# Two graph layers in one block, self-loop terms made per stretch of 250 nodes, denominators turned with the sums

**Trace summary.** The page is one execution under the profiler, slowest core; times in us unless marked ns, Lnnn a source line. Parts: engine busy times, 40 slices in busy tenths (PEclk is TensorE's granted clock), DMA queues, the critical chain, the costliest instruction groups (busy, mean ns, idle before and its releaser), DMA issues. The chain is left out here.

```text
span 2151.6 us, 36565 instructions
## 1 busy us (share of the span) xinstructions
PE 1499.0 (70%) x8215; PEld 1338.0 (62%) x8215; DVE 1413.4 (66%) x4276; ACT 561.7 (26%) x1615; POOL 1579.7 (73%) x1669
## 2 busy tenths in 40 slices
PE   7654444444444444444459999999999999999997
PEld 6553433333333333343358888888888888888886
DVE  4676556556565555565556777777777877777776
ACT  3323223223223223223211232232222222222222
POOL 7577777777777777777547777777777777777775
PEclk8555555555555555555555555555555555555555
DMA  7343333333333333333245565555565555555553
GB/s 162 73 87 74 77 75 75 79 74 74 80 73 74 81 74 73 81 74 72 59 124 150 146 153 149 147 153 148 148 154 150 146 151 151 145 152 150 149 154 83
DMA packets 232223, 241.69 MB, mean 112 GB/s; under 512 B 99244, under 2 KB 205004, under 8 KB 232172
## 3 DMA queue, kind: packets, MB, share of 16 engines
q0 software_dynamic: 66560, 126.07, 25.9%
q1 hardware_dynamic: 154087, 103.22, 19.0%
q10 hardware_dynamic: 11525, 11.88, 1.8%
HBM read 227.04 MB, written 13.96 MB: 112 GB/s over the span
## 5 line engine op out<-in xcount | busy, mean ns | idle before, releaser
L1111 POOL DMA_INDIRECT got<-T,idx x832 | 786.9, 946 | 283.8 <-issue 278.4
L753 POOL DMA_INDIRECT got<-T,idx x800 | 759.4, 949 | 257.8 <-issue 241.5
L872 PE MATMUL bank<-hot,msg 128*100 128x40 f32 x1664 | 323.5, 370 | 533.3 <-DVE msg L983 533.3
L872 PEld LDWEIGHTS bank<-hot,msg 128*100 128x100 f32 x1664 | 292.9, 281 | 552.0 <-DVE msg L983 552.0
L1200 PE MATMUL ps_e<-w_e,attr_t 97*128 97x96 f32 x1664 | 413.9, 430 | 10.5 <-DVE prod_e L1248 8.8
L1200 PEld LDWEIGHTS ps_e<-w_e,attr_t 97*128 97x128 f32 x1664 | 375.8, 331 | 23.7 <-issue 23.0
L1210 PE MATMUL ps_acc<-hot,msg 128*104 128x40 f32 x1664 | 322.6, 369 | 18.9 <-DVE msg L1278 14.2
L1210 PEld LDWEIGHTS ps_acc<-hot,msg 128*104 128x104 f32 x1664 | 308.7, 290 | 40.5 <-DVE msg L1278 40.3
L1244 DVE TENSOR_TENSOR prod<-got,ps_dst 128x384 f32<-128x384 f32 x208 | 115.1, 553 | 209.1 <-DMA got<-T,idx 207.1
L1186 PE MATMUL ps_attr<-cst,attr 128*96 128x128 f32 x832 | 222.4, 423 | 16.0 <-DMA attr<-in_edge_attr_dram 16.0
L951 DVE TENSOR_TENSOR sc_a<-got,bank 128x16 f32<-128x16 f32 x200 | 34.3, 171 | 300.6 <-DMA got<-T,idx 261.6
(11 more groups left out here) (162 smaller groups left out, 1750.4 us busy)
## 6 DMA issues: line engine op xcount, KB each, us to landing
dst_b<-REL SPq DMA_DIRECT2D x416, 120.0 KB
attr<-in_edge_attr_dram SPq DMA_DIRECT2D x208, 192.0 KB, 3.2
got<-T,idx POOLq DMA_INDIRECT x1632
T<-kv ACTq DMA_DIRECT2D x25, 187.5 KB
win<-QT SPq DMA_DIRECT2D x208, 22.5 KB
QT<-q_t ACTq DMA_DIRECT2D x25, 140.6 KB
win<-DT SPq DMA_DIRECT2D x208, 1.9 KB
out_dram<-y ACTq DMA_DIRECT2D x25, 93.8 KB
```

The source lines that it names most:

```text
L753: pool.indirect_dma_start(got[:, g % RING, j, :], None, d.T0, bass.IndirectOffsetOnAxis(ap=s.idx[:, g, j:j + 1], axis=0)).then_inc(gathere ...
L872: ins = pe.matmul(ps_acc[0:ACC0, 0:WIN], msg[:, n % PAR, j, :], hot[:, n % HOTS, j, :], start=(j == 0), stop=(j == QUAD - 1))
L1111: pool.indirect_dma_start(got[:, g % RING, j, :], None, d.T1, bass.IndirectOffsetOnAxis(ap=s.idx[:, g, j:j + 1], axis=0)).then_inc(gathere ...
```

**Timings so far.**

| what | value |
|---|---|
| time, median of 3 runs | 2150.87 us (2149.33 to 2154.01) |
| the profiled execution: own time, span | 2154.29 us, 2151.6 us |
| busy share of the span: GpSimd (POOL), TensorE (PE), VectorE (DVE), ScalarE (ACT) | 73%, 70%, 66%, 26% |
| layer 0 gathers (L753) | 800, busy 759.4 us, mean 949 ns |
| layer 0 loop, stretch 460 to 500 us: POOL, PE, DVE busy | 30.24, 17.82, 23.40 us |
| layer 1 loop, stretch 1500 to 1600 us: POOL, PE, DVE busy | 75.63, 94.08, 75.47 us |
| granted clock of TensorE in both loops | 0.50 |

**Reference program.**

```python
N, E = 6250, 106250            # edges sorted by dst; 6250 of them in the list are self loops
# layer 0: graph attention, 4 heads of 24; it appends a self loop per node of its own
src = concatenate([edge_index[0], loop]); dst = concatenate([edge_index[1], loop])
h = (x @ W).reshape(N, 4, 24)
e = leaky_relu(a_src[src] + a_dst[dst], 0.2)
e = exp(e - segment_max(e, dst)[dst])
out = segment_sum((e / segment_sum(e, dst)[dst])[:, :, None] * h[src], dst)
x = layernorm(x + (ln_g * norm(x + (out + gat_bias) @ proj_W.T + proj_b) + ln_b))
# layer 1: attention with edge features, 8 heads of 12, no added self loops
K, V, Q, Eh = x @ Wk + bk, x @ Wv + bv, x @ Wq + bq, edge_attr @ We + be
score = exp(clip((K[src] * Q[dst] / sqrt(12) * Eh).sum(-1), -5, 5))
out = segment_sum(V[src] * score, dst) / (segment_sum(score, dst) + 1e-6)
x = layernorm(x + out)
```

**Patch.** Layer 1 joins the block of layer 0: its buffers take rooms that are free by then, its gathers wait only for the stores of K and V (`kv_stored`), and only the first load of Q windows waits for the Q store. Layer 0 no longer writes all self-loop terms before its loop. The accumulator is cleared at the start of the kernel, and each turn makes, turns and adds the terms of 250 nodes. The relative offsets are cast and stored before the pre-gathered groups are multiplied. In layer 1 ScalarE copies sums and denominators of a window together, TensorE turns both, and VectorE divides with nodes on the partitions; before, a reciprocal over 8 partitions was spread by a matmul. The K and V copies of ScalarE come ahead of the Q copies.

```diff
+        for k in range(2):                       # scalar, ahead of the loop over pre-gathered groups
+            act.wait_ge(rel_made, k + 1)
+            act.activation(rel_16[:, k, :]..., rel_f[:, k, :]..., ACT.Copy).then_inc(s.rel_16_made, 1)
+        act.wait_ge(s.rel_16_made, 2)
+        act.dma_start(d.REL..., rel_16[:, :, :]).then_inc(s.rel_stored, 16)
         for g in range(RING + 1):
...
-            if g == RING // 2:
-                (the same cast and store)
...
-        dve.memset(s.acc[0][:, z.N:z.NPAD], 0.0).then_inc(s.ones_set, 1)
+        dve.memset(s.acc[0][:, :], 0.0).then_inc(s.ones_set, 1)
...
 def turns(...):
             for k in slots:
+                if with_own and 0 <= k < RING:
+                    own(k, it, at, done)
                 slot(k, it, p, at, rd, lambda c, k=k: has(k + c))
...
     def scalar(act):                             # layer 0
-        act.wait_ge(s.rel_16_made, 2)
         act.wait_ge(prep, 6)
-        act.activation(ps_exp[0:NP, 0:z.NBK * H0]..., own_s[:, :, :], ACT.Exp).then_inc(own_exp, 1)
-        act.activation(own[:, :, D:ACC0], own_s[:, :, :], ACT.Exp).then_inc(own_exp, 1)
-        for n, (a, b) in enumerate(own_cuts):
-            act.wait_ge(own_turned, n + 1)
-            act.activation(to, ps_own[n % PAR]..., ACT.Copy).then_inc(own_in, 1)
+        act.activation(own_e[:, :, :], own_s[:, :, :], ACT.Exp).then_inc(own_exp, 1)
...
     def tensor(pe):                              # layer 0
-        for n, (a, b) in enumerate(own_cuts):
-            ...
-            for j in range(b - a):
-                ins = pe.transpose(ps_own[n % PAR]..., own[:, a + j, :], s.ident[0:NP, 0:NP])
+        def own_terms(k, it, at, done):
+            if k == 2:
+                pe.wait_ge(own_done, done + 1)
+                pe.wait_ge(acc_done, at + (k + 1))
+                for h in range(HALF):
+                    ins = pe.transpose(ps_own[0:ACC0, h * NP:(h + 1) * NP], own[:, h, :], s.ident[0:NP, 0:NP])
+                ins.then_inc(own_turned, 1)
...
     def vector(dve):                             # layer 0
-        dve.wait_ge(s.rel_turned, 2)
-        dve.wait_ge(s.rel_16_made, 2)
-        dve.wait_ge(own_exp, 1)
-        dve.tensor_tensor(own[:, :, 0:D]..., s.tab0[:, :, 0:D]..., over(ps_exp...), ALU.mult).then_inc(own_done, 1)
+        def own_terms(k, it, at, done):
+            both = bass.ds(it * HALF, HALF)
+            if k == 1:
+                dve.wait_ge(own_turned, done)
+                dve.tensor_tensor(own[:, :, 0:D]..., s.tab0[:, both, 0:D]..., over(own_e[:, both, :], D0), ALU.mult)
+                dve.tensor_copy(own[:, :, D:ACC0], own_e[:, both, :]).then_inc(own_done, 1)
+            if k == 3:
+                dve.wait_ge(own_turned, done + 1)
+                dve.wait_ge(acc_done, at + k)
+                dve.wait_ge(sum_done, at + (k + HOTS))
+                w = halves(acc[0:ACC0, bass.ds(it * CW, CW)])
+                dve.tensor_tensor(w, w, ps_own[0:ACC0, 0:CW]..., ALU.add).then_inc(own_in, 1)
+                dve.wait_ge(own_in, done + 1)
...
-                if isinstance(it, int) and it == 0 and n == 0:
-                    dve.wait_ge(own_in, len(own_cuts))
...
 def edge_phase1:                                 # a part of the first block now
     def gpsimd(pool):
+        pool.wait_ge(s.kv_stored, p_all * (z.NW * 16) + 16)
...
     def vector(dve):
+        dve.memset(acc[0:ACC1, :], 0.0).then_inc(s.ones_set, 1)      # was the last step of layer 0's block
...
     def node(k, w, at, wi):
+            (scalar, k == 1)  act.activation(agg[:, :], acc[0:ACC1, bass.ds(w * CW, CW)], ACT.Copy)
+            (tensor, k == 2)  for h: pe.transpose(ps_o[0:NP, h * P:h * P + ACC1], halves(agg[:, :])[:, h, :], ...)
+            (vector, k == 3)  tensor_scalar(den, sums[:, :, D:ACC1], 1e-6, add); reciprocal(d_inv, den) on 125x16;
+                              tensor_tensor(o, sums[:, :, 0:D], over(d_inv, D1), mult); tensor_tensor(v, x1, o, add)
-            (vector, k == 1)  den = acc[D:ACC1] + 1e-6; reciprocal(d_inv, den) on 8x250
-            (tensor, k == 1)  pe.matmul(ps_t[0:D, 0:CW], s.sel1[D:ACC1, :], d_inv[D:ACC1, :])
-            (vector, k == 2)  tensor_tensor(agg_t, acc[0:D], ps_t, mult)
```

More of the change, by code:

```diff
@@ L134, in first_phase @@
     idx_0 = sb("idx_0", [P, RING, QUAD], I32)
-    dst_i = sb("dst_i", [z.GP, 2, GE + 1], I32)
-    src_i = sb("src_i", [z.GP, 2, GE], I32)
+    dst_i = s.room_e[0:z.GP, 0:2 * GE + 2].rearrange("t (k e) -> t k e", k=2)
+    src_i = s.room_e[0:z.GP, 2 * GE + 2:4 * GE + 2].rearrange("t (k e) -> t k e", k=2)
     first_i = sb("first_i", [z.GP, 2], I32)
@@ L162, in first_phase @@
     w_turned, w_copied = sem("w_turned"), sem("w_copied")
-    att_made, comp_done, w_x_made = sem("att_made"), sem("comp_done"), sem("w_x_made")
+    w_made, comp_done = sem("w_made"), sem("comp_done")
     bias_made = sem("bias_made")
@@ L269, in scalar @@
                 act.activation(s.w_proj[0:D, :], ps_w[0:D, 0:D], ACT.Copy).then_inc(w_copied, 1)
+        for k in range(2):
+            act.wait_ge(rel_made, k + 1)
+            act.activation(rel_16[:, k, :].rearrange("t (j p) -> t j p", j=QUAD),
+                           rel_f[:, k, :].rearrange("t (p j) -> t j p", j=QUAD), ACT.Copy).then_inc(s.rel_16_made, 1)
+        act.wait_ge(s.rel_16_made, 2)
+        act.dma_start(d.REL.rearrange("(k t) e -> t k e", k=2), rel_16[:, :, :]).then_inc(s.rel_stored, 16)
         for g in range(RING + 1):
@@ L277, in scalar @@
                                ps_h[(z.NXG + g - 1) % PAR][:, 0:QUAD * ACC0], ACT.Copy).then_inc(s.x_kept, 1)
-            if g == RING // 2:
[L279 to L282, removed]
-                act.wait_ge(s.rel_16_made, 2)
-                act.dma_start(d.REL.rearrange("(k t) e -> t k e", k=2), rel_16[:, :, :]).then_inc(s.rel_stored, 16)
             if g in (RING // 2, RING - 2):
@@ L323, in tensor @@
         pe.wait_ge(w_copied, 1)
-        pe.wait_ge(att_made, 2)
+        pe.wait_ge(w_made, 2)
         pe.matmul(ps_m[0:D, 0:2 * H0], w_t[:, :], attm[:, :, :].rearrange("p a h -> p (a h)"),
@@ L327, in tensor @@
         turn(1)
-        pe.wait_ge(w_x_made, 2)
+        pe.wait_ge(w_made, 4)
         for g in range(z.NXG):
@@ L333, in tensor @@
             if g == z.NXG // 2 - 1:
-                pe.wait_ge(src_made, 1)
+                pe.wait_ge(ends_made, 1)
                 lanes(ps_i, src_f, 0, idx_turned)
                 pe.wait_ge(s.idx_copied, 1)
-                pe.wait_ge(src_made, 2)
+                pe.wait_ge(ends_made, 2)
                 lanes(ps_i, src_f, 1, idx_turned)
@@ L409, in vector @@
         for a in range(2):
-            dve.tensor_scalar(attm[:, a, :], s.heads[0:D, :], att[:, a:a + 1], None, ALU.mult).then_inc(att_made, 1)
-        dve.tensor_copy(w_x[:, 0:D], w_raw[:, :]).then_inc(w_x_made, 1)
+            dve.tensor_scalar(attm[:, a, :], s.heads[0:D, :], att[:, a:a + 1], None, ALU.mult).then_inc(w_made, 1)
+        dve.tensor_copy(w_x[:, 0:D], w_raw[:, :]).then_inc(w_made, 1)
         dve.wait_ge(comp_done, 1)
-        dve.tensor_copy(w_x[:, D:ROW0], ps_m[0:D, 0:2 * H0]).then_inc(w_x_made, 1)
+        dve.tensor_copy(w_x[:, D:ROW0], ps_m[0:D, 0:2 * H0]).then_inc(w_made, 1)
         def product(g):
@@ L424, in vector @@
         for k in range(2):
-            dve.tensor_copy(src_f[:, k, :], src_i[:, k, :]).then_inc(src_made, 1)
+            dve.tensor_copy(src_f[:, k, :], src_i[:, k, :]).then_inc(ends_made, 1)
         cut = z.NXG // 2
@@ L436, in vector @@
                 product(cut + k)
-            dve.tensor_copy(dst_f[:, k, :], dst_i[:, k, 0:GE]).then_inc(dst_made, 1)
+            dve.tensor_copy(dst_f[:, k, :], dst_i[:, k, 0:GE]).then_inc(ends_made, 1)
         dve.wait_ge(s.prep, 1)
         dve.tensor_tensor(bad[:, 1:3], first_f[:, :], need[:, :], ALU.is_lt).then_inc(s.prep, 1)
-        dve.wait_ge(dst_made, 2)
+        dve.wait_ge(ends_made, 4)
         dve.tensor_tensor(reach[:, :], dst_f[:, :, GE - 1], first_f[:, :], ALU.subtract).then_inc(s.prep, 1)
@@ L600, in exact_max_phase, with turns @@
     return nothing, nothing, tensor, gpsimd, vector
-def turns(eng, z, s, first, last, slot, node, passed):
+def turns(eng, z, s, first, last, slot, node, passed, own=None):
     p_all = eng.value_load(s.passes[0:1, 0:1], min_val=1, max_val=z.NPASS)
@@ L617, in turn @@
             wi = eng.snap(windows + (it - LAG)) if with_node else None
+            with_own = own is not None and not (isinstance(it, int) and it == z.NIT - 1)
+            done = eng.snap(windows + it) if with_own else None
             for k in slots:
+                if with_own and 0 <= k < RING:
+                    own(k, it, at, done)
                 slot(k, it, p, at, rd, lambda c, k=k: has(k + c))
@@ L676, in edge_phase0 @@
     got = s.got
-    dst_b = sb("dst_b", [K3, FEED, GE], I16)
+    dst_b, hot, hot_t = s.dst_b, s.hot, s.hot_t
+    msg = s.msg[:, :, :, 0:ACC0]
     win = sb("win", [K3, FEED, 2 * H0], BF16)
```

(138 more changed lines are left out.)

500 lines of the change are left out of this document (248 added, 252 removed).

**After the run.** Change in run time: -0.76%.

The changed kernel takes 2135.64 us (median of 6 runs, 2132.53 to 2137.40), the kernel before 2151.96 us in the same comparison: a ratio of 0.9924, 95% interval 0.9911 to 0.9937, or 16.3 us. The profiled execution took 2136.23 us, with a span of 2134.4 us against 2151.6 us. The forecast was 2129.5 us, with a range up to 2140.

A forecast was written before the change was run, and what follows sets the result against it. GpSimd's gather issue was taken to pace both loops; gains of 12 us at the start, 7.4 between the layers and 2 at the end sum to 21.4, from 2150.9 to 2129.5 us, range 2121 to 2140.

The forecast's parts named there:

- The main cause: Both layers' loops run at GpSimd's gather issue pace; time changes only where GpSimd stands still or behind its last gather.
- 278.4 us of "issue" in layer 1: Layer 1 loop: 832 gathers take 786.9 us of work and 278.4 us of issue time, nearly without buffer waits.
- The start: GpSimd's 14.17 us stand at the full ring, ahead of the layer 0 loop's scoring, shrinks by about 12 us.
- scoring would begin near 62 to 63 us: Start of layer 0's loop: scoring, at 77.78 us before, begins some 15 us sooner with the offsets stored earlier.
- The 3 us given back by the first turn: Layer 0's first window: its self-loop terms and their waits give back about 3 us of the sooner scoring.
- The earlier store of the offsets: Ahead of layer 0's loop: with the offsets stored earlier, scoring begins near 62 to 63 us, some 15 us sooner.
- Between the layers: After the K and V store, gathering resumes near 1087 instead of 1094.48 us, freed of clearing and block change: 7.4 us.
- The end: Last window's chain loses the 1.71 us reciprocal and the spreading matmul, gains a copy of about 0.4 us: 2 us.
- Inside layer 0: Each turn gets about 1 us VectorE work and 2 to 3 us TensorE waits, against some 16 idle: no cost.
- The way to 2180 us: Self-loop additions in layer 0's 25 turns make VectorE set the pace, 2 us a turn; chance of slower 0.04.
- The clearing of the accumulator at the start: Clearing the whole accumulator takes about 5.3 us in a stretch where VectorE waits for loads anyway.

**Why the prediction was right in direction and 5 us too high in gain.**

**The main cause, as forecast.** GpSimd issues indirect gathers every 1.25 us in both layers, and the time changes only by how long it stands between them. The gathers took the same time before and after (759.4 and 759.3 us busy in layer 0, 786.9 and 786.7 in layer 1), and the two loops together gained 0.5 us. The gain lies in three standstills: 9.0 us before the gathers of group 16 (the first that must wait until a buffer of the ring has been used), 5.6 us between the layers, 2.05 us behind the last gather. The largest single piece is the place of the self-loop terms: with them made at once ahead of the loop again, and everything else kept, the way from the exponential of the self-loop scores to the gathers of group 16 grew from 32.8 to 39.8 us, by 7.0 us, and the time rose by 5.8 us.

**A row read a little wrong.** The forecast took 278.4 us of "issue" in layer 1 as the pace of the gathers. In the kernel before, 30.60 us of them are the standstill ahead of the first gather of that layer; the rest, 247.8 us, is the 0.30 us behind each gather. The sum does not hang on it.

**The start: right in kind, 12 us forecast, 9.0 measured.** The step that failed was that scoring would begin near 62 to 63 us, 15 us sooner; it began at 65.95, 11.8 us sooner. The forecast let scoring follow the exponential by 1 to 2 us. But the first load of the loop is issued only 1.6 us behind the exponential (58.99 us), VectorE's first one-hot starts 3.3 us after that, and the first score 2.0 us after that: 7.0 us in all, and 7.0 to 7.5 us in all six profiles without the self-loop terms ahead of the loop. Before, 5.2 us of products and 9.9 us of transposes for the self-loop terms hid this chain, which was there all along. The chain was thus taken 5 to 6 us too short. The miss in the gain is only 3 us, in the main because the exponential itself started 2.0 us sooner than before, where the forecast left it in place; that part of the agreement is luck. The 3 us given back by the first turn were right: without the terms in the turns, first score to group 16 took 23.1 us instead of 25.8.

**The earlier store of the offsets was counted as a help to scoring, and the load does not wait for it.** With the cast and store of the offsets alone put back among the pre-gathered groups, the store went out 10.1 us later and the first load still came 1.6 us after the exponential; the ratio was 0.9921 against 0.9924. Of the 9.0 us, 7.0 come from the self-loop terms. The other 2.0 us are the exponential's own start, 58.99 against 60.98 us, and their cause stays open: in the seven profiles of the changed kernel and its variants it lies between 56.46 and 59.80 us, and the earlier cast may or may not have a part in it.

**Between the layers: right in kind, 7.4 us forecast, 5.6 measured.** The forecast let the first gather follow the store of K and V by some 2.4 us; it took 4.29 us, against 9.87 before. This term was mis-sized by 1.8 us, and the 4.29 is no accident of one profile: in the six profiles where the gathers wait for the store alone it was 4.29 to 4.40 us. That the gathers may run ahead of VectorE and TensorE was right: with the gathers held back until the accumulator was cleared, store to first gather took 10.7 us, and the loop behind, 1039.6 us, made nothing up. The K and V copies, moved ahead of the Q copies, brought the store 0.5 us nearer to the products that they follow (3.07 us behind their start, 3.54 before), but the stretch from the last gather of layer 0 to that store stayed at 21.65 us (21.68 before); no run tries this part alone.

**The end: 2 us forecast, 2.05 measured.** With the old reciprocal over 8 partitions and its spreading matmul alone put back, the way from the last gather to the end was 17.97 us again instead of 15.86, and the loop of layer 1 stayed at 1039 us.

**Inside layer 0: no cost forecast, none measured.** The additions brought VectorE and TensorE waits of 1.7 to 1.8 us in each turn, and the loop took 962.0 us against 962.1 before. Leaving the terms out of the turns made it no shorter (962.9 us). The way to 2180 us, VectorE setting the pace, did not open.

**The clearing of the accumulator at the start: called free, and free as far as can be seen, though not for the reason given.** It did not lie wholly in a stretch of waiting: it kept the first product back by 1.0 us (11.07 against 10.03 us with the clearing moved to just ahead of the layer 0 loop). The second product, behind a load of x, came no sooner without it (15.02 against 14.91 us): the wait for that load took up the microsecond.

The mis-sized terms, 3 us at the start and 1.8 us between the layers, make up 4.8 us, and the loops' 0.5 us goes the other way: 21.4 us forecast, 17.2 us between the spans, 16.3 us between the medians.

**What to carry to other kernels.**

Find the engine that issues at a fixed pace, list the moments at which it stands, and price a change by those alone: here 25 turns of extra waits cost nothing that shows, and 15 us of work ahead of the loop cost 7. When work is moved off such a path, look for the chain that it covered, loads and first operations above all, since the stall shrinks only down to that chain. Two layers in one block pay where the second can start on the one store that it reads, ahead of a clearing that only its later steps need. Behind the last gather every step counts, and there a reciprocal over 8 partitions (1.71 us) is dearer than one over 125 (0.25 us).

**What the runs showed that was not expected.**

The start of the exponential, which ends the preparation, moved between 56.46 and 59.80 us among the changed kernel and its six variants. Four of these have the same instructions up to that point, and they alone span the whole range (56.46, 57.69, 58.99 and 59.80 us). In these four the start goes with the moment at which TensorE's granted clock returns from 0.50 (1.2 GHz) to 1.00 (2.4 GHz) while it multiplies the pre-gathered groups: the mean clock of the stretch from 48 to 52 us was 0.88 and 0.76 in the first two and 0.50 in the others, and from 52 to 56 us it was 0.87 and 0.62 in these. Busy time by stretch (us, then PE, PEld, DVE, ACT and POOL busy with counts, granted clock, DMA share, GB/s) of the kernel whose gathers wait for the clearing (exponential at 56.46 us):

```profile
48.00:52.00 4.00, 4.00 (x34) 3.97 (x33) 0.00 (x0) 3.15 (x6) 2.93 (x4) 0.88 0.65 64
52.00:56.00 4.00, 3.88 (x34) 3.57 (x32) 0.00 (x0) 3.04 (x6) 2.94 (x4) 1.00 0.49 71
```

of the changed kernel (58.99 us):

```profile
48.00:52.00 4.00, 4.00 (x21) 3.97 (x21) 0.00 (x0) 1.51 (x4) 3.08 (x4) 0.50 0.61 72
52.00:56.00 4.00, 4.00 (x34) 3.97 (x33) 0.00 (x0) 3.29 (x6) 2.82 (x3) 0.87 0.60 74
```

and of the kernel before (60.98 us):

```profile
52.00:56.00 4.00, 2.40 (x12) 2.40 (x13) 0.00 (x0) 2.53 (x5) 3.08 (x4) 0.69 0.64 119
56.00:60.00 4.00, 4.00 (x21) 3.97 (x20) 0.00 (x0) 2.12 (x4) 3.09 (x4) 0.50 0.25 49
```

At the lower clock TensorE gets 21 matmuls done in 4 us, at the higher one 34 and more. In the kernel before it was idle for 1.6 of the 4 us from 52 us on, and the clock was back at 0.50 for the next stretch. The row behind that idle time, in the kernel before and in the one with the cast and store of the offsets put back:

```profile
53.60 2.03 PE L375 MATMUL bank<-w_x,x_t 96*128 96x100 f32 x8 [1.78 <-ACT x_t L257]
...
53.19 1.14 PE L375 MATMUL bank<-w_x,x_t 96*128 96x100 f32 x8 [0.68 <-ACT x_t L257]
```

In both, TensorE waits for a copy that ScalarE makes only after the cast of the offsets, which takes 2.1 us. In the kernel before, the clock had come back to 1.00 by 51 us, TensorE had run ahead and stood for 1.78 us, and from 54 us on the clock was 0.50. In the other kernel the clock came back later, the wait was 0.68 us, and the clock stayed at 1.00. So a cast among the copies can cost time when TensorE runs ahead of it, and this is one possible source of the 2.0 us by which the exponential starts sooner in the changed kernel, which casts earlier. It is not shown to be the source: each kernel has one profile, and equal instructions already differ by 3.3 us.

The Trainium skill (TensorE: Matmul & The Clock Gate, Part 1) says that the point at which the clock rises differs between runs of the same kernel; the four profiles with equal instructions up to there agree.
